# Final steps of three column passes placed inside the fourth, w2 sums reordered, and the C products moved from GpSimd to VectorE

**Profile.** One profiled execution on the slowest core, in us unless ns is written; L12 is line 12 of the kernel. 1 busy time (PEld: TensorE's weight loads), 2 busy tenths in 40 slices (PEclk: granted clock), 3 DMA queues, 4 the chain that ended last, 5 costly groups with the idle time before them and its releaser, 6 DMA issues.

```text
span 1740.7 us, 18929 instructions; the slowest of 8 cores (1706.3 to 1740.7 us)
## 1 busy us (share of the span) xinstructions
PE 1372.9 (79%) x6466; PEld 613.5 (35%) x6466; DVE 1031.8 (59%) x870; ACT 834.9 (48%) x728; POOL 172.9 (10%) x156
## 2 busy tenths in 40 slices
PE   0587689999999999999967595233999999999900
PEld 0333344333333334444423242122444444444400
DVE  5954562699999996333234688888533333342334
ACT  5753362688888884222134577666323232232211
POOL 0010100022222222000000000000001000000233
PEclk9788899999999999999988787555999999999955
DMA  6632963444444446563387744244746445453798
GB/s 197 229 109 101 268 230 115 135 147 146 149 146 149 147 145 196 126 135 70 100 206 184 193 162 139 97 156 174 251 147 211 150 164 187 157 194 121 200 262 264
DMA packets 92206, 289.78 MB, mean 166 GB/s; under 512 B 9040, under 2 KB 17360, under 8 KB 73232
## 3 DMA queue, kind: packets, MB, share of 16 engines
q1 hardware_dynamic: 48576, 196.17, 34.8%
q0 software_dynamic: 15088, 41.95, 11.0%
q10 hardware_dynamic: 28448, 50.46, 7.9%
HBM read 250.00 MB, written 56.62 MB: 176 GB/s over the span
## 4 chain that ended last, share of the span: by engine, by line
PE 52%; DMA 17%; DVE 13%; issue 11%; ACT 5%; ACTq 1%; SPq 0%; DVEq 0%; POOL 0%; POOLq 0%
PE pm L934 22%; PE pm L779 15%; PE pm L862 6%; DMA row<-S1sc 5%; PE pm L849 3%; DVE d L627 2%; DMA zb<-S2sc 2%; DMA out<-zb 2%; PE pm L827 2%; DVE d L635 2%; DMA xt<-x_sh 2%; PE pm L839 1%; DMA sin<-ssc 1%; ACT k2T L441 1%; DVE row L711 1%
## 5 line engine op out<-in xcount | busy, mean ns | idle before, releaser
L779 PE MATMUL pm<-sl,k1T 128*128 128x512 bf16 x2048 | 481.2, 392 | 34.3 <-ACT k1T L356 26.5
L934 PE MATMUL pm<-sg,k2T 128*128 128x512 bf16 x2048 | 445.0, 381 | 1.4 <-ACT k2T L452 1.4
L779 PEld LDWEIGHTS pm<-sl,k1T 128*128 128x128 bf16 x2048 | 197.3, 100 | 318.7 <-issue 112.7
L934 PEld LDWEIGHTS pm<-sg,k2T 128*128 128x128 bf16 x2048 | 201.0, 98 | 245.2 <-issue 5.5
L724 DVE TENSOR_REDUCE aw<-w2f 128x1 f32<-128x2048 f32 x64 | 145.5, 2284 | 195.1 <-DMA w2f<-w2blk 195.1
L462 ACT ACTIVATE sg<-w2f 128x2048 bf16<-128x2048 f32 x62 | 118.5, 1911 | 270.8 <-PE pm L934 260.2
L920 PE MATMUL pm<-eyeb_t,k2c 128*128 128x128 bf16 x512 | 53.4, 283 | 128.0 <-DVE k2c L718 112.3
L495 DVE TENSOR_REDUCE aw<-w1f 128x1 f32<-128x2048 f32 x64 | 144.9, 2267 | 7.4 <-DMA w1f<-w1blk 7.3
L905 PE MATMUL pm<-WoB,yfB 128*128 128x512 bf16 x512 | 121.0, 401 | 29.4 <-ACT sev L416 23.3
L297 ACT ACTIVATE sl<-w1f 128x2048 bf16<-128x2048 f32 x64 | 121.0, 1900 | 7.1 <-DMA w1f<-w1blk 4.4
L635 DVE TENSOR_TENSOR_SCAN d<-a,d 128x1024 f32<-128x1024 f32 x32 | 113.2, 3537 | 0.0
(11 more groups left out here) (107 smaller groups left out, 1262.8 us busy)
## 6 DMA issues: line engine op xcount, KB each, us to landing
w1f<-w1blk SPq DMA_DIRECT2D x64, 1024.0 KB, 5.4
w2f<-w2blk SPq DMA_DIRECT2D x64, 1024.0 KB, 4.9
S1sc<-ev ACTq DMA_DIRECT2D x128, 256.0 KB, 2.5
row<-S1sc SPq DMA_DIRECT2D x32, 1024.0 KB, 8.1
xt<-x_sh POOLq DMA_DIRECT2D x16, 1024.0 KB, 6.5
WgB<-Wg POOLq DMA_DIRECT2D x16, 512.0 KB, 5.7
WoB<-Wo POOLq DMA_DIRECT2D x4, 2048.0 KB, 26.2
ssc<-sev ACTq DMA_DIRECT2D x32, 256.0 KB, 4.2
```

Of the source, the lines that this page charges most:

```text
L779: m = e.matmul(bank(n % 4), k1T[:, k * TOWN + t * 128:k * TOWN + (t + 1) * 128], sl[ib % 2][:, k * 512:(k + 1) * 512], start=(k == 0), sto ...
L934: m = e.matmul(bank(t), k2T[t][:, ic * 128:(ic + 1) * 128], sg2[q % 6][:, c * 512:(c + 1) * 512], start=(ic == 0), stop=(ic == 63))
```

**Starting point.**

- time, median of 3 runs (lowest, highest): 1732.35 us (1730.15, 1820.19)
- the profiled execution's own time: 1742.27 us
- its span, slowest core: 1740.7 us (cores 1706.3 to 1740.7)
- TensorE / VectorE / ScalarE / GpSimd busy: 79% / 59% / 48% / 10%
- matmuls of the w2 product (L934): 445.0 us busy, first starts at 1209.1, last at 1653.8 us
- w2 piece, 1024 KB, issue to landing, median: 4.9 us
- S1 tile store, 256 KB, issue to landing, median: 2.5 us
- S2 tile store by GpSimd's queue, 256 KB, from 1450 to 1600 us, median: 7.5 us
- z, s, x tile loads, 256 KB, from 1625 us on, median: 11.4, 12.2, 12.6 us
- output store, 256 KB, from 1625 us on, median: 8.3 us
- DMA engines' share and rate from 1630 us on: 0.92, 263 GB/s

**Task.**

```python
xn = layernorm(x)                                   # x: (4, 2048, 2048)
# recurrent branch
p = xn @ Wx;  B, C, db = split(p, [128, 128, 32])
delta = softplus(db[..., :, None] + B[..., None, :])        # 32 heads x 128 states
h_t = exp(delta_t * A) * h_(t-1) + delta_t ** 2             # scan over 2048 steps
y = einsum('blhn,bln->blh', h, C)                           # the "C products"
s = ((y[..., None] + xg * Dp).reshape(b, l, 2048) * sigmoid(xn @ Wg + bg)) @ Wo
# feed-forward branch, weights as sign(w) * mean(|w|), inputs rounded to 8-bit steps
k = bit_linear(xn, w1, b1)                                  # 2048 -> 8192
f = bit_linear(gelu(k), w2, b2)                             # 8192 -> 2048
out = x + s * silu(f)
```

**Change tried.** The w2 pieces of the last pass are summed (not signed) early, one extra load of each placed between the pieces of passes 2 and 3, so that mean(|w2|) is known before pass 3 ends. The order of all loads is ORDER2, with (piece, is it signed, is it summed). Pass 4's pieces are loaded by GpSimd's queue; SyncE's queue then loads z, s and x of the final steps and issues the stores. The final steps of tiles 0 to 23 run beside pass 4, in 4 tile buffers instead of 8 and with 2 buffers each for s and x instead of 6. "Plus x" moves from GpSimd to VectorE. ScalarE does SiLU of about 2.4 tiles after each sign of pieces 53 to 62. TensorE does the last four pieces tile by tile, once all 64 signs are done. Apart from this, the product by C moves from GpSimd to VectorE (weigh).

```diff
+    ORDER2 = []
+    for q in range(64):
+        ORDER2.append((q, True, q < 48))
+        if 16 <= q < 48 and q % 2:
+            ORDER2.append((48 + (q - 16) // 2, False, True))
+    def f2_tile_end(db, t):
+        return 8 * (16 * db + 15) + t + 1 if db < 3 else 8 * 60 + 4 * (t + 1)
...
@@ SyncE @@
+            def final_loads(v):
+                db, t = v // 8, v % 8
+                if v == 0:
+                    for i in range(8):
+                        e.wait_ge(S2_out[i], 16 * 3)
+                if db < 3:
+                    if v >= 4:
+                        e.wait_ge(o_out[v % 4], 16 * (v // 4))
+                    e.dma_start(out=zb[v % 4][:], in_=S2_hbm[v]).then_inc(z_in[v % 4], 16)
+                    if v >= 2:
+                        e.wait_ge(ms_done, v - 1)
+                elif v == 24:
+                    e.wait_ge(sgn2, 64)
+                e.dma_start(out=s_place(v)[:], in_=s_hbm[v]).then_inc(s_ready(v)[0], 16)
+                if 2 <= v < 24:
+                    e.wait_ge(ax_done, v - 1)
+                if v == 28:
+                    e.wait_ge(ax_done, 24)
+                e.dma_start(out=x_place(v)[:],
+                            in_=x_hbm[TOWN + t * 128:TOWN + (t + 1) * 128, db * 512:(db + 1) * 512]
+                            ).then_inc(x_ready(v)[0], 16)
+
+            def store_out(v):
+                e.wait_ge(ax_done, v + 1)
+                e.dma_start(out=out_hbm[(v % 8) * 128:(v % 8 + 1) * 128, (v // 8) * 512:(v // 8 + 1) * 512],
+                            in_=zb[v % 4][:]).then_inc(o_out[v % 4], 16)
+
+            for i in range(PLACE2[48]):
+                if i >= 3:
+                    e.wait_ge(sgn2, SIGNS2[i - 3])
+                    e.wait_ge(abs2, SUMS2[i - 3])
+                e.dma_start(out=w2f[i % 3][:], in_=w2_hbm[ORDER2[i][0]]).then_inc(w2_in[i % 3], 16)
...
             for v in range(32):
+                final_loads(v)
+                if v >= 2:
+                    store_out(v - 2)
...
@@ ScalarE @@
+            def silu(v):
+                e.wait_ge(fz_done, v + 1)
+                e.activation(out=zb[v % 4][:], in_=zb[v % 4][:], func=AF.Silu).then_inc(si_done, 1)
...
                     e.activation(out=sg2[q % 6][:], in_=w2f[i % 3][:], func=AF.Sign).then_inc(sgn2, 1)
+                    if 53 <= q < 63:
+                        for v in range((q - 53) * 12 // 5, (q - 52) * 12 // 5):
+                            silu(v)
...
@@ VectorE @@
+            def weigh(h):
+                e.wait_ge(sc_done, 2 * h + 2)
...
+                d = d_t[(2 * h + 1) % 6]
+                e.tensor_mul(d[:], d[:], Cfm[:]).then_inc(yp_done, 1)
...
                     scan(n - 40)
+                    if n % 2 == 0 and n >= 42:
+                        weigh((n - 42) // 2)
...
+            def plus_x(v):
+                e.wait_ge(ms_done, v + 1)
+                e.wait_ge(*x_ready(v))
+                e.tensor_add(zb[v % 4][:], zb[v % 4][:], x_place(v)[:]).then_inc(ax_done, 1)
...
             for v in range(32):
                 db, t = v // 8, v % 8
                 if db < 3:
-                    e.wait_ge(z_in[v % 8], 16 * (v // 8 + 1))
-                    src = zb[v % 8][:]
+                    e.wait_ge(z_in[v % 4], 16 * (v // 4 + 1))
+                    src = zb[v % 4][:]
                 else:
-                    e.wait_ge(f2_done, 8 * 63 + t + 1)
-                    e.wait_ge(o_out[v % 8], 16 * (v // 8))
+                    e.wait_ge(f2_done, f2_tile_end(3, t))
+                    e.wait_ge(o_out[v % 4], 16 * (v // 4))
                     src = bank(t)
...
                 if v >= 1:
                     times_s(v - 1)
+                if v >= 2:
+                    plus_x(v - 2)
...
@@ TensorE @@
+            for q in range(60):
                 e.wait_ge(sgn2, q + 1)
                 for t in range(8):
+                    group2(q, t)
+
+            e.wait_ge(sgn2, 64)
+            for t in range(8):
+                for q in range(60, 64):
+                    group2(q, t)
...
@@ GpSimd @@
-            for h in range(H):
-                e.wait_ge(sc_done, 2 * h + 2)
...
-                e.tensor_mul(d[:], d[:], Cfm[:]).then_inc(yp_done, 1)
+            e.wait_ge(yp_done, 32)
...
+            spill(0)
+            spill(1)
+
+            for q in range(48, 51):
+                w2_load(PLACE2[q])
...
+            for q in range(51, 53):
+                w2_load(PLACE2[q])
+            spill(2)
+            for q in range(53, 64):
+                w2_load(PLACE2[q])
```

More of the change, by code:

```diff
@@ L76, in gate_of, with sums_upto @@
         return n - 107 if 107 <= n < 123 else None
+    ORDER2 = []
[3 more added lines that the diff above has]
+            ORDER2.append((48 + (q - 16) // 2, False, True))
+    SIGNS2 = [sum(s for _, s, _ in ORDER2[:i + 1]) for i in range(len(ORDER2))]
+    SUMS2 = [sum(a for _, _, a in ORDER2[:i + 1]) for i in range(len(ORDER2))]
+    PLACE2 = {q: i for i, (q, sign, _) in enumerate(ORDER2) if sign}
+    LAST_SUM = max(i for i in range(len(ORDER2)) if ORDER2[i][2])
+    def sums_upto(q):
+        return [i for i in range(PLACE2[q] + 1) if ORDER2[i][2]]
+    def f2_tile_end(db, t):
+        return 8 * (16 * db + 15) + t + 1 if db < 3 else 8 * 60 + 4 * (t + 1)
     with ExitStack() as ctx:
@@ L144, in build_program @@
         al2B = sb("al2B", 3584, 128, F32)
-        zb = [sb(f"zb{i}", (126 + 2 * i) * KB, 512, F32) for i in range(8)]
-        sin = [sb(f"sin{i}", (70 + 2 * i) * KB, 512, F32) for i in range(6)]
-        xin = [sb(f"xin{i}", (82 + 2 * i) * KB, 512, F32) for i in range(6)]
+        zb8 = [sb(f"zb{i}", (126 + 2 * i) * KB, 512, F32) for i in range(8)]
+        zb = zb8[:4]
+        sin = [sb(f"sin{i}", (134 + 2 * i) * KB, 512, F32) for i in range(2)]
+        xin = [sb(f"xin{i}", (138 + 2 * i) * KB, 512, F32) for i in range(2)]
+        sin8 = [sb(f"sin8_{i}", (70 + 2 * i) * KB, 512, F32) for i in range(8)]
+        xin8 = [sb(f"xin8_{i}", (86 + 2 * i) * KB, 512, F32) for i in range(4)]
         pm = ctx.enter_context(nc.psum_tensor("pm", [128, 4096], F32))
@@ L182, in build_program @@
         s_out = [S(f"s_out{i}") for i in range(3)]
-        w2_in = [S(f"w2_in{i}") for i in range(3)]
+        w2_in, w2p_in = [S(f"w2_in{i}") for i in range(3)], [S(f"w2p_in{i}") for i in range(3)]
         sgn2, abs2, f2_done = S("sgn2"), S("abs2"), S("f2_done")
@@ L188, in build_program @@
         b2_in = S("b2_in")
-        z_in = [S(f"z_in{i}") for i in range(8)]
-        s_in = [S(f"s_in{i}") for i in range(6)]
-        xf_in = [S(f"xf_in{i}") for i in range(6)]
+        z_in = [S(f"z_in{i}") for i in range(4)]
+        s_in = [S(f"s_in{i}") for i in range(2)]
+        xf_in = [S(f"xf_in{i}") for i in range(2)]
+        s8_in, x8_in = [S(f"s8_in{i}") for i in range(8)], [S(f"x8_in{i}") for i in range(8)]
         fz_done, si_done, ms_done, ax_done = S("fz_done"), S("si_done"), S("ms_done"), S("ax_done")
-        o_out = [S(f"o_out{i}") for i in range(8)]
+        o_out = [S(f"o_out{i}") for i in range(4)]
         block = ctx.enter_context(nc.Block())
@@ L201, in bank_bf, with w2_ready, s_place, x_place @@
             return pmb[:, b * 1024:(b + 1) * 1024]
+        def w2_ready(i):
+            first = PLACE2[48]
+            if i < first:
+                return w2_in[i % 3], 16 * (i // 3 + 1)
+            return w2p_in[i % 3], 16 * ((i - first) // 3 + 1)
+        def s_place(v):
+            return sin[v % 2] if v < 24 else sin8[v - 24]
+        def x_place(v):
+            return xin[v % 2] if v < 24 else xin8[v - 24] if v < 28 else (sin + xin)[v - 28]
+        def s_ready(v):
+            return (s_in[v % 2], 16 * (v // 2 + 1)) if v < 24 else (s8_in[v - 24], 16)
+        def x_ready(v):
+            return (xf_in[v % 2], 16 * (v // 2 + 1)) if v < 24 else (x8_in[v - 24], 16)
         def wo_of(t):
@@ new lines, in store_out @@
+            def store_out(v):
[7 more added lines that the diff above has]
+                e.dma_start(out=w2f[i % 3][:], in_=w2_hbm[ORDER2[i][0]]).then_inc(w2_in[i % 3], 16)
+                if i == 8:
@@ L255, in _ @@
                     e.wait_ge(q2_done, 64)
+                    for j in range(3):
+                        e.wait_ge(s_out[j], 16 * (11, 11, 10)[j])
                     e.dma_start(out=b2B[:], in_=b2B_hbm).then_inc(b2_in, 16)
[L258 to L267, removed]
-            for v in range(32):
[L269 to L281, removed]
@@ L282, in _ @@
-            for b in range(8):
-                e.wait_ge(o_out[b], 16 * 4)
+            for v in range(32):
+                final_loads(v)
+                if v >= 2:
+                    store_out(v - 2)
+            for v in range(30, 32):
+                store_out(v)
+            for b in range(4):
+                e.wait_ge(o_out[b], 16 * 8)
         @block.scalar
@@ L452, in _ @@
                     e.activation(out=k2T[t][:, p * 1024:(p + 1) * 1024], in_=bank_bf(4 + n % 2), func=AF.Copy).then_inc(tev_done, 1)
+            def silu(v):
```

(109 more changed lines are left out.)

**Forecast.** The final-tile loop, one z load in flight, was taken to bound: 1558 + 21 x 8.5 = 1736 us, then 3, 28 and 9 us, about 1776 us of span, near 1770 of time; range 1720 to 1802.

**Effect.** New time over old: 1.0189, so slower.

| | before | after |
|---|---|---|
| median time | 1730.28 us | 1763.17 us |
| ratio, 95% interval | | 1.0189 [1.0157, 1.0222] |
| span of the profiled execution, slowest core | 1740.7 us | 1764.9 us |
| last matmul of the w2 product starts (slowest core) | 1653.8 us | 1757.6 us |
| from there to the end of the span | 87 us | 7 us |

The account below looks back on a forecast made before the run.

Parts of the forecast that it names:

- slower by over 2%: Whole kernel: the changed kernel takes over 2% longer than before; chance 0.52.
- within 2%: Whole kernel: the changed kernel's time stays within 2% of the time before; chance 0.38.
- The mechanism: Final tiles beside pass 4: SyncE's order keeps one z load in flight at a time; TensorE stalls waiting for signs.
- The size of a turn: New loop over final tiles: z load 5 us plus about 3.5 us of steps and issues, 8.5 us a tile.
- the steps: Within each tile's turn: three VectorE steps (0.75, 0.68, about 0.68) and three issues, about 3.5 us in all.
- The start: Loop's beginning: z starts near 1552 us after the third pass's spills; first three loads overlap, counting from 1558 us.
- What hangs behind the loop: After tile 23's scale step: SiLU and sign 3 us, TensorE's four pieces 28, last tile's steps and store 9.
- The strongest way to the other side: Final-tile loop: z lands in about 3 us, 6.5 us a tile, ending near 1727 us, not slower.
- The C products: Scan stage, product moved from GpSimd to VectorE: about 1.24 us a head won, about 1.2 us lost, even.

**Why the prediction was right, and where its numbers came from.**

The kernel became 1.9% slower, 1763.17 us. I had forecast 1770 us and called slower by over 2% the likeliest (0.52); the measured interval, 1.6 to 2.2%, lies on both sides of that line, so the runs do not decide between this and "within 2%" (0.38). The mechanism held. That the time came within 7 us is in part luck, since errors of size went both ways.

- **Main cause: the final steps of the first 24 tiles run one tile at a time.** Each such tile is first read back from HBM (its z load), then scaled, passed through SiLU, multiplied by s, added to x and stored. In SyncE's order the z load of a tile is issued behind the store of the tile three before it; that store waits for plus-x, which VectorE does only after the scale step of the tile just before the one to be loaded, and that waits for its own z load. So one z load is in flight at a time. A tile costs 7.6 us beside the last quarter of the w2 product, where it cost 3.8 us in the old tail with 8 buffers, and DMA stands at 0.54 to 0.64. Moving the one plus-x call ahead of the wait for z, nothing else, took the tile to 5.3 us and the kernel from 1763.17 to 1706.97 us, which is faster than before the change (ratio 0.9871). That is the number that shows the cause: 23 turns shorter by 2.2 us are 52 of these 56 us.
- **The size of a turn.** I estimated 5 us for a z load and 3.5 us for the steps and issues, 8.5 together. From tile 2 to tile 23 a turn took 7.8 us: 2.9 us for steps and issues, as VectorE starts the next step 0.6 to 0.7 us behind the last, and 4.9 us until the z load let the next scale step start. The term that I had oversized was the steps. The start was missed twice: the first z load went out at 1542.9 us, where I had 1552, but the first three loads took 8.5 to 14.7 us until their scale steps, where I had about 5, so the scale step of tile 2 came at 1560.9 us against my 1558. With 21 turns shorter by 0.7 us the scale step of tile 23 came at 1725.0 us, where I had 1736. The span was then 11 us below my 1776, the time only 7 below my 1770, because I had taken 6 us from the span for the time and it was 2. The Trainium skill, in "DMA: Bandwidth & Descriptors", section "Anatomy of one DMA — SWDGE (gpsimd) path", gives a DMA a fixed part of about 2.0 us beside its bytes over 436 GB/s. By that formula, an estimate from the page, 256 KB would take 2.6 us. The page speaks of GpSimd's path; SyncE's loads here had a median of 4.1 us, and 3.4 for x, with other loads in flight, and no z load took less than 3.7 us on this core. So no run here tests the formula, and the trace's number is the one to plan with.
- **What hangs behind the loop.** The last sign stands behind tile 23's SiLU and TensorE's last four pieces behind all signs. From the scale step of tile 23 to the end of the span it is 39.9 us, where I had 3 + 28 + 9 = 40. But the gate is not what costs. With one SiLU behind each of the last signs instead of 2.4, TensorE finished 100 us earlier and the kernel took 1764.92 us, since the loop and the last 8 tiles behind it are the longer chain either way. A few us that the earlier finish could have given were lost again in the loop, at 8.2 us a tile; why is not shown.
- **The strongest way to the other side** was a z load that lands in 3 us. It took 4.1 in the median and 5.1 in the first half of the stretch, where w2 pieces go beside it. With the last ten pieces cut to a sixteenth the z load took 4.0 us there and the kernel 1744.26 us: even then not faster than before.
- **The C products** I had called even, 1.24 us won and 1.2 us lost a head. They came out a little better: the scan that ran beside GpSimd's product fell by 1.30 us and the product cost 1.19 on VectorE. Alone on the old kernel the move gave 1722.57 us, ratio 0.9971 [0.9943, 0.9999]. The sum by rows is 32 x 0.11 = 3.6 us; whatever more there is lies within the interval. If the two halves of the change add up, which no run shows, the final steps' half costs about 40 us (1763 against 1723) and the C half hides a few of it. The mechanism in this trace: before, the first scan of a head started 0.9 us behind GpSimd's product (448.06 and 447.17 us), which ended at 449.53, and the scan took 3.62 us instead of 2.27, 1.35 us more, close to the 1.47 us that the product still had to go. The Trainium skill, "SBUF — State Buffer", section "Who interferes with whom", says that a VectorE instruction with two SBUF inputs contends with a GpSimd instruction that reads SBUF, and calls the port pair that they share an exclusive lock. The trace agrees: the 1.35 us are nearly the whole 1.47, and with GpSimd's product gone the scan took 2.29 us in the old kernel too.
- **TensorE's clock** was granted at 1.00, the 2.4 GHz level, from 1330 to 1530 us, where its matmuls ran without a gap. While TensorE worked in pieces between waits it fell, to 0.55 on the mean from 1660 to 1725 us, nearly the 1.2 GHz level. The last stretch of 128 matmuls, which begins after 63 us of idling, took 29.6 us instead of the 27.8 of four pieces at full clock, so the fall cost 2 us there.

**What to carry to other kernels.**

Before filling a gap with a loop that was a tail, write down its round trip: which load may be issued only after which step, through every in-order queue and every engine's program order, and divide by the number of tiles that share the trip. Here half the buffers and "finish tile v-2" placed behind "wait for tile v" turned a loop of 3.8 us a tile with DMA at 0.92 into a chain of waits of 7.6 us with DMA half idle. Order alone gave back 56 us; more buffers in the new place were not tried. When an engine shows a long wait, follow it down before blaming it: TensorE's wait fell from 99 to 16 us without moving the time at all.

**What the runs showed that I had not expected.**

- Issuing each z load one tile earlier in SyncE's order gave only 22 us of the 45 expected (1741.33 us). The wait for the buffer, now at the head of each turn of the queue, also held back the s and x loads and the next store; the chain then read store, issues, store (5.8 and 1.4 us).
- With plus-x moved ahead of the wait for z, DMA went to 0.93 and 284 GB/s beside the w2 product, and z loads from 5.1 to 6.8 us. Even at its 5.3 us a tile the 24 tiles outlast the last pass at full speed: 23 x 5.3 is 122 us, against 111 us for 16 pieces of 6.95. Whether another order or more buffers could bring a tile lower is not shown.
- ScalarE went back and forth between sign and SiLU in the last pass with a single table load (1.28 us, before the first SiLU).
